# Graph layer with attention and experts: the edge loop with a gather ring of 8 and more steps of lead, x kept in DRAM

**Profile.** The page is one execution under the profiler, slowest core; times in us unless marked ns, Lnnn a source line. Parts: engine busy times, 40 slices in busy tenths (PEclk is TensorE's granted clock), DMA queues, the critical chain, the costliest instruction groups (busy, mean ns, idle before and its releaser), DMA issues. The chain is left out here.

```text
span 3672.6 us, 72940 instructions
## 1 busy us (share of the span) xinstructions
PE 2665.3 (73%) x17447; PEld 1860.7 (51%) x17448; DVE 2253.2 (61%) x5968; ACT 1118.1 (30%) x2612; POOL 2261.4 (62%) x2161
## 2 busy tenths in 40 slices
PE   4888864888888888887666666676673518999930
PEld 2444433555555555555555555555552516888830
DVE  5888876666666666676665666655557931111148
ACT  2333322444444444443222222222221101222200
POOL 2777754776777777777777777777776570000046
PEclk9999986999999999999888888878886558999965
DMA  4000002333333333333333333333332136677734
GB/s 134 29 29 29 29 19 80 100 97 96 98 95 99 97 102 99 98 99 90 103 103 101 103 103 102 102 101 101 103 102 49 60 127 214 226 237 228 238 120 137
DMA packets 270832, 392.84 MB, mean 107 GB/s; under 512 B 106830, under 2 KB 183148, under 8 KB 270678
## 3 DMA queue, kind: packets, MB, share of 16 engines
q0 software_dynamic: 91088, 256.16, 25.0%
q1 hardware_dynamic: 172230, 128.16, 11.8%
q10 hardware_dynamic: 7392, 7.34, 0.6%
HBM read 336.90 MB, written 56.17 MB: 107 GB/s over the span
## 5 line engine op out<-in xcount | busy, mean ns | idle before, releaser
L917 POOL DMA_INDIRECT rows_g<-node_rows,idx x1568 | 1629.4, 1039 | 605.1 <-issue 490.4
L1139 PE MATMUL p_m<-msg,sel 128*128 128x264 f32 x3520 | 1027.5, 442 | 0.3 <-issue 0.3
L1139 PEld LDWEIGHTS p_m<-msg,sel 128*128 128x128 f32 x3520 | 726.8, 217 | 122.5 <-issue 0.4
L1102 DVE TENSOR_TENSOR msg<-rows_g,msg 128x1024 f32<-128x1024 f32 x440 | 537.5, 1222 | 351.6 <-ACT msg L1011 350.1
L962 ACT COPY sel_t<-p_st 128x512 bf16<-128x512 bf16 x441 | 259.5, 588 | 779.2 <-POOLq L922 469.8
L1118 PE MATMUL p_st<-ident_bf,sel_bf 128*128 128x128 bf16 x1764 | 187.6, 234 | 424.8 <-DVE sel_bf L1029 421.6
L1029 DVE TENSOR_SCALAR sel_bf<-iota_bf,dst_t 128x128 bf16<-128x128 bf16 x1764 | 341.4, 291 | 192.1 <-issue 158.8
L955 ACT CAST sel<-sel_bf 128x512 f32<-128x512 bf16 x441 | 273.1, 619 | 477.3 <-PE p_m L1139 406.6
L1118 PEld LDWEIGHTS p_st<-ident_bf,sel_bf 128*128 128x128 bf16 x1764 | 108.5, 102 | 455.4 <-DVE sel_bf L1029 449.9
L1130 PEld LDWEIGHTS p_m<-adm_parts,sel_t 128*128 128x128 bf16 x5292 | 201.9, 98 | 241.0 <-issue 209.9
L1726 POOL DMA_DIRECT2D slot_y<-ysb x64 | 34.7, 542 | 463.8 <-DVE ysb L1716 463.8
(11 more groups left out here) (311 smaller groups left out, 3376.5 us busy)
## 6 DMA issues: line engine op xcount, KB each, us to landing
wa<-in_L_ffn_w_dram SPq DMA_DIRECT2D x64, 512.0 KB, 3.9
wb<-in_L_ffn_w_dram SPq DMA_DIRECT2D x64, 512.0 KB, 5.2
rows_g<-node_rows,idx POOLq DMA_INDIRECT x1568
xs<-slot_x SPq DMA_DIRECT2D x64, 256.0 KB, 3.2
slot_y<-ysb POOLq DMA_DIRECT2D x64, 256.0 KB, 4.4
bb<-in_L_ffn_b_dram SPq DMA_DIRECT2D x64, 128.0 KB, 5.2
qs<-qn_dram ACTq DMA_DIRECT2D x14, 512.0 KB, 3.7
node_rows<-row SPq DMA_DIRECT2D x50, 132.0 KB, 1.7
```

What stands on the lines that cost most here:

```text
L917: pool.indirect_dma_start(rows_g[:, j, u, :], None, node_rows, bass.IndirectOffsetOnAxis(ap=idx[j][:, u:u + 1], axis=0)).then_inc(gathered ...
L1102: dve.tensor_tensor(m4, g3[:, :, 0:D].rearrange("p u (h e) -> p u h e", h=H), msg[j % 2][:, :, D:ROW].unsqueeze(3).broadcast_to([P, TC, H, ...
L1139: mm = pe.matmul(p_m[j % 2][:, 0:ROW], sel[j % 2][:, u * P:(u + 1) * P], msg[j % 2][:, u, :], start=(u == 0), stop=(u == TC - 1))
```

**Starting point.**

| what | us |
|---|---|
| median time, 3 runs | 3681.17 |
| the profiled execution, its time | 3674.57 |
| its span | 3672.6 |
| GpSimd busy | 2261.4 (62%) |
| TensorE matmul busy | 2665.3 (73%) |
| VectorE busy | 2253.2 (61%) |
| ScalarE busy | 1118.1 (30%) |
| gathers of `rows_g`: 1568, mean 1039 ns | 1629.4 |
| idle of GpSimd before them | 605.1 |
| message product on VectorE: 440, mean 1222 ns | 537.5 |
| message sum on TensorE: 3520, mean 442 ns | 1027.5 |

**Computes.**

```python
xn = layernorm(x)
# graph attention (the edge loop)
xw = (xn @ W).reshape(N, 8, 32)
e = leaky_relu(a_src[src] + a_dst[dst], 0.2)
ex = exp(e - segment_max(e, dst)[dst])
out = segment_sum(xw[src] * (ex / segment_sum(ex, dst)[dst])[:, :, None], dst)
x = x + relu(out + bias) + mix(xn)         # mix: the query work
# experts
x = x + layernorm(h + top2_moe(h)) * gamma + beta   # h = layernorm(x)
```

**Change tried.** The ring has 8 slots in place of 4. SyncE waits for each gathered chunk and counts it; GpSimd did both before. VectorE waits for that count now, ScalarE no longer does. Selection runs three steps ahead of the message in place of one, turning and spreading two, the logits one; messages and selections have 4 buffers in place of 2. A gathered row carries 8 more values, the source logits times 0.2, so that leaky_relu becomes one addition of 16 columns and one maximum. x goes to DRAM in setup; the mix is added there, through a tile `xq` that ScalarE's queue loads and stores, and x is read back in five parts in the gating stage.

```diff
-R = 4
+R = 8
@@ gathers (GpSimd)
-                    if not (isinstance(ch, int) and ch == 0):
-                        k = (j - 1) % R
-                        pool.wait_ge(gathered[k], chunk_in(ch - 1, k))
-                        pool.sem_inc(chunks_in, 1)
@@ SyncE
+                def arrived(ch, j):
+                    sp.wait_ge(gathered[j], chunk_in(ch, j))
+                    sp.sem_inc(chunks_in, 1)
...
+                with sp.Fori(1, CHUNKS // R - 1) as i:
                     for j in range(R):
-                        body(i * R + j, j)
+                        arrived(i * R + j, j)
+                        fetch(i * R + R + j, j)
@@ ScalarE
                 def take_turned(s, j):
-                    need = act.value_load(need_row[0:1, bass.ds(s, 1)], min_val=1, max_val=CHUNKS)
-                    act.wait_ge(chunks_in, need)
                     act.wait_ge(sel_turned, s + 1)
...
+                def load_x(n):
+                    wait(act, x_stored, n * 16)
+                    act.dma_start(xq[:], x_res[...]).then_inc(x_loaded, 16)
...
-                    take_turned(s + 1, j + 1)
-                    wait(act, msg_summed, s - 1)
-                    act.wait_ge(logit_ready, s + 1)
-                    act.activation(msg[j % 2][:, :, D:ROW], lg[j % 2][:], ACT.Exp).then_inc(weight_ready, 1)
-                    widen(s + 1, j + 1)
+                    take_turned(s + 2, k + 2)
+                    widen(s + 2, k + 2)
+                    weights(s + 1, k + 1)
@@ VectorE
+                def logits(s, j):
+                    g = rows_g[:, bass.ds(slot_of(s), 1), :, :].rearrange("p a u f -> p (a u) f")
+                    need = dve.value_load(need_row[0:1, bass.ds(s, 1)], min_val=1, max_val=CHUNKS)
+                    dve.wait_ge(chunks_in, need)
+                    dve.wait_ge(dst_spread, s + 1)
+                    dve.tensor_tensor(lg2[j % 2][:], g[:, :, D:RG], p_e(j)..., ALU.add)
+                    dve.drain()
+                    wait(dve, weight_ready, s - 1)
+                    dve.tensor_tensor(lg[j % 2][:], lg2[j % 2][:, :, 0:H], lg2[j % 2][:, :, H:2 * H], ALU.max).then_inc(logit_ready, 1)
...
                 def body(s, k, n, last):
+                    select(s + 3, k + 3)
+                    logits(s + 1, k + 1)
                     if not (isinstance(s, int) and s < 2):
+                        accumulate(s - 2, k - 2, block_of(s - 2))
                     query(k, n, last)
+                    message(s, k)
@@ TensorE
-                    turn(s + 1, j + 1)
+                    b = block_of(s + 2)
+                    turn(s + 2, k + 2)
                     if not (isinstance(s, int) and s == 0):
-                        aggregate(s - 1, (j - 1) % R)
+                        aggregate(s - 1, k - 1)
+                    spread(s + 2, k + 2, b)
                     if n is not None:
                         query(n, k)
-                    spread(s + 1, j + 1, b)
@@ gating stage, SyncE
+                for ph in range(PHASES):
+                    sp.dma_start(resid[:, ph * TP:(ph + 1) * TP, :], x_res[...]).then_inc(resid_in[ph], 16)
```

More of the change, by code:

```diff
@@ L34 @@
 ROW = D + H
+RG = D + 2 * H
 V1 = C + 1
@@ L132, in ps, with sem @@
         return ctx.enter_context(nc.psum_tensor(name, shape, F32))
-    def sem(name, ctx=None):
-        return (ctx or top).enter_context(nc.semaphore(name))
+    given = []
+    def sem(name, ctx):
+        given.append(ctx.enter_context(nc.semaphore(name)))
+        return given[-1]
     with top:
-        node_rows = nc.dram_tensor("node_rows", (T * P, ROW), F32).ap()
+        node_rows = nc.dram_tensor("node_rows", (T * P, RG), F32).ap()
+        x_res = nc.dram_tensor("x_res", (TQ * P, D), F32).ap()
         qn_dram = nc.dram_tensor("qn_dram", (TQ * P, D), F32).ap()
@@ L188, in gps_layer @@
         setup = ExitStack()
+        resid = sb("resid", [P, T, D], ctx=setup)
         adm = sb("adm", [P, T, 2 * H], ctx=setup)
@@ L300, in _ @@
                                    pattern=[[-P, T]], channel_multiplier=-1)
-                for ap, vec, n in ((b_qkv, bqkv, 3 * D), (b_proj, bproj, D), (b_gnn, gnn_bias, D)):
+                for ap, vec, n in ((b_qkv, bqkv, 3 * D), (b_proj, bproj, D)):
                     pool.dma_start(ap[:], bcast_rows(vec, n)).then_inc(b_in, 16)
@@ L407, in gps_layer @@
             xt = [sb(f"xt{i}", [P, 2, P], ctx=c) for i in range(2)]
-            row = [sb(f"row{i}", [P, ROW], ctx=c) for i in range(2)]
+            row = [sb(f"row{i}", [P, RG], ctx=c) for i in range(2)]
             qk = [sb(f"qk{i}", [P, 2 * D], ctx=c) for i in range(2)]
@@ L453, in gps_layer @@
             q_out = [sem(f"q_out{i}", c) for i in range(2)]
+            x_out = sem("x_out", c)
             sums_ready = sem("sums_ready", c)
@@ L659, in body @@
                     sp.dma_start(qn_dram[bass.ts(t, P), :], qst[s][:]).then_inc(q_out[s], 16)
+                sp.dma_start(x_res[0:T * P, :].rearrange("(t p) f -> p t f", p=P), resid[:]).then_inc(x_out, 16)
                 pairs(sp, T, body)
+                sp.wait_ge(x_out, 16)
                 for s in range(2):
@@ L715, in _ @@
             def _(pool):
+                for old in done_with:
+                    pool.sem_clear(old)
                 pool.iota(ci[:], [[1, CHUNKS]], base=0, channel_multiplier=0).then_inc(chunk_nr, 1)
@@ L758, in _ @@
                 dve.drain()
-                dve.scalar_tensor_tensor(out=adm[:, :, H:2 * H], in0=shift[:], scalar=SLOPE, in1=shift[:], op0=ALU.mult, op1=ALU.max)
+                dve.scalar_tensor_tensor(out=shift[:], in0=shift[:], scalar=SLOPE, in1=shift[:], op0=ALU.mult, op1=ALU.max)
+                dve.drain()
+                dve.scalar_tensor_tensor(out=adm[:, :, H:2 * H], in0=adm[:, :, 0:H], scalar=SLOPE, in1=shift[:], op0=ALU.mult, op1=ALU.subtract)
+                dve.drain()
+                dve.tensor_tensor(adm[:, :, 0:H], adm[:, :, 0:H], shift[:], ALU.subtract)
                 dve.drain()
@@ L804, in gps_layer @@
             idx = [sb(f"idx{i}", [P, TC], I32, ctx=c) for i in range(R)]
[L805 to L808, removed]
+            rows_g = sb("rows_g", [P, R, TC, RG], ctx=c)
+            msg = [sb(f"msg{i}", [P, TC, ROW], ctx=c) for i in range(4)]
+            sel_bf = [sb(f"sel_bf{i}", [P, TC, P], BF16, ctx=c) for i in range(4)]
+            sel = [sb(f"sel{i}", [P, TC * P], ctx=c) for i in range(4)]
             sel_t = [sb(f"sel_t{i}", [P, TC * P], BF16, ctx=c) for i in range(2)]
+            lg2 = [sb(f"lg2_{i}", [P, TC, 2 * H], ctx=c) for i in range(2)]
             lg = [sb(f"lg{i}", [P, TC, H], ctx=c) for i in range(2)]
+            xq = sb("xq", [P, GT4, D], ctx=c)
             qs = sb("qs", [P, GT4, D], ctx=c)
@@ L821, in gps_layer @@
             q_in = sem("q_in", c)
+            x_loaded = sem("x_loaded", c)
+            mix_added = sem("mix_added", c)
+            x_stored = sem("x_stored", c)
             act_filled = sem("act_filled", c)
@@ L929, in _, with fetch @@
                         body(i * R + j, j, done[j])
-                pool.wait_ge(gathered[R - 1], chunk_in(CHUNKS - 1, R - 1))
-                pool.sem_inc(chunks_in, 1)
             @block.sync
             def _(sp):
-                def body(ch, j):
-                    if not (isinstance(ch, int) and ch < R):
-                        sp.wait_ge(gathered[j], chunk_in(ch - R, j))
+                def fetch(ch, j):
                     sp.dma_start(idx[j][:], src_pad[bass.ds(ch, 1), :].rearrange("a (p u) -> (a p) u", u=TC)).then_inc(idx_in[j], 16)
+                def arrived(ch, j):
+                    sp.wait_ge(gathered[j], chunk_in(ch, j))
+                    sp.sem_inc(chunks_in, 1)
                 for j in range(R):
-                    body(j, j)
-                with sp.Fori(1, CHUNKS // R) as i:
+                    fetch(j, j)
+                for j in range(R):
+                    arrived(j, j)
+                    fetch(R + j, j)
+                with sp.Fori(1, CHUNKS // R - 1) as i:
                     for j in range(R):
-                        body(i * R + j, j)
+                        arrived(i * R + j, j)
+                        fetch(i * R + R + j, j)
+                for j in range(R):
+                    arrived(CHUNKS - R + j, j)
             @block.scalar
@@ L953, in widen @@
                     act.wait_ge(sel_ready, s + 1)
-                    wait(act, msg_summed, s - 1)
-                    act.copy(sel[j % 2][:], sel_bf[j % 2][:].rearrange("p u d -> p (u d)")).then_inc(sel_wide, 1)
+                    wait(act, msg_summed, s - 3)
+                    act.copy(sel[j % 4][:], sel_bf[j % 4][:].rearrange("p u d -> p (u d)")).then_inc(sel_wide, 1)
                 def take_turned(s, j):
-                    need = act.value_load(need_row[0:1, bass.ds(s, 1)], min_val=1, max_val=CHUNKS)
-                    act.wait_ge(chunks_in, need)
                     act.wait_ge(sel_turned, s + 1)
@@ L962, in take_turned, with weights, store_x @@
```

(105 more changed lines are left out.)

18 lines of the change are left out of this document (10 added, 8 removed).

**Estimate beforehand.** The prediction took GpSimd's gathers to set the edge loop's pace, with the compute chain lagging in the first half. From 3681 us it took 85 us and added 8 us for reading x: 3604 us, range 3560 to 3660 us.

**After the run.** Change in run time: +0.96%.

The changed kernel takes 3720.22 us (median of 6 runs, 3718.61 to 3721.55) where the kernel before, run beside it, takes 3685.39 us (3679.83 to 3690.26). The ratio is 1.0096, 95% interval 1.0083 to 1.0109: slower by about 35 us. The profiled execution has a span of 3711.7 us, 39.1 us more than before.

The account below looks back on a forecast made before the run.

Parts of the forecast that it names:

- GpSimd's gathers set the pace of the second half: Edge loop from 1750 us on: 189 gathers start per 250 us, one per 1.32 us, GpSimd waiting only for its own issue.
- the first half would go faster by 85 us: Edge loop with query work mixed in: deeper ring and earlier logits and selection give compute slack, saving 85 us.
- GpSimd's 79.3 us of waiting for a slot: First half of the edge loop: GpSimd's waits for a free slot, nearly all of these 79.3 us to go.
- a ceiling of 120 us: First half of the edge loop: most that could go if its 748 gathers came every 1.32 instead of 1.48 us.
- longer gathers: First half of the edge loop: gathers of 1.07 us against 1.00 us, likely from denser VectorE work, expected to stay.
- the gathers of the second half would stay at 1.00 us: Second half of the edge loop: mean gather length of 1.00 us, taken as unchanged.
- strongest rival: Edge loop: new VectorE order or denser VectorE work lengthens 1568 gathers by 0.08 us, 125 us, ending near 3729 us; slower 0.09.
- reading x back, 8 us: Start of the gating stage: x read again, 29 us in all, only the first of five parts ahead of use; 8 us added.

**Why the prediction was wrong.**

The forecast was 3604 us (3560 to 3660 us), faster; measured were 3720 us, 35 us slower than the kernel before. Two steps failed: the first half of the loop, with the query work, did not get faster, and the gathers of the second half got longer.

**The main cause of the measured outcome.** VectorE's message product reads two tensors from SBUF, and a gather that GpSimd starts while it runs (more than 0.1 us behind its start) is held until 0.82 us after the product's end, up to 1 us longer than its 0.95 us. The change moved the product's start against the gathers' starts in the second half of the loop, where GpSimd sets the pace. Of the 232 products of that half, 132 started at most 0.2 us behind a gather's start before, where they do no harm; after, 17 do. Ahead of a gather by at most 0.2 us, where they cost the most, are 92 after and 46 before, and between the two 120 after and 51 before; in each kernel three start behind the last gather. The extra time of the gathers in that half, over 0.945 us each, went from 52 to 130 us, and the step there from 4.72 to 4.95 us. An extra VectorE operation of 0.29 us in front of the product, in the 232 steps of that half of the changed kernel, took the kernel from 3720 to 3682 us, which is the time before. With the product replaced in both kernels by an operation of the same length with one SBUF input, gathers took 0.95 us on average and the changed kernel was 54 us faster than its counterpart (3586 against 3639 us). VectorE's addition of a vector in SBUF held each of the 18 gathers that started inside it, and its addition of a PSUM tile, as long and with as much to write, none of 4. So the new pipeline is sound, and the collision takes all of its gain and 35 us more.

Why the product's start moved is read from the traces and was not tried. Before, GpSimd itself counted each chunk between two gathers, and from 1750 us on 133 of ScalarE's 219 copies, two operations ahead of the product, waited for that count, so that most products came at one place in GpSimd's sequence. After, SyncE counts, and 118 of 220 times VectorE's logits waited for that; from there on other work leads to the product.

The Trainium skill says this of the chip on its page "SBUF — State Buffer", section "SBUF: two separate sides": VectorE and GpSimd share a pair of SBUF ports, which an instruction of VectorE with two SBUF inputs takes for its whole length against a GpSimd instruction that reads SBUF, and whichever starts first has it while the other waits. The traces agree in one direction only: a gather, which reads its indices from SBUF, takes 0.94 us when it starts 0.11 us ahead of the product and 1.94 us when it starts 0.10 us behind it, and the one-input sum of 1.22 us holds none. But the product that starts 0.11 us behind a running gather takes 1.22 us all the same; it does not wait for the gather's end.

**Right: GpSimd's gathers set the pace of the second half.** In each of the two pipelines that half followed the length of the gathers. In the changed kernel a step took 4.95 us at 1.11 us a gather, 4.79 us at 1.07 us with the short delay, and 4.37 us at 0.95 us with the one-input sum; in the kernel before it took 4.83 us at 1.05 us with a delay of 0.69 us, 4.72 us at 1.01 us, and 4.52 us at 0.95 us. At 0.95 us the new pipeline's step is 0.15 us shorter.

**Wrong: the first half would go faster by 85 us.** The reasoning was that GpSimd's 79.3 us of waiting for a slot would go, that the compute engines would get slack, and that the gathers of that half, one per 1.48 us, would come near the other half's one per 1.32 us: a ceiling of 120 us. By its own rows 52 us of that ceiling are longer gathers (0.07 us for each of 748), which it let stay, so that 68 us were left and 85 us were taken. The wait fell only to 56.6 us and the step from 5.33 to 5.31 us, and step 208 came 2 us earlier. A ring that is twice as deep lets GpSimd run ahead (some 7.4 chunks at step 200 for 3.9, with chunks spread evenly over the steps), but a wait for a slot is a sign that the consumer is slower; it does not make the consumer faster. The 3.5 chunks more of lead, four gathers of 1.41 us each, are worth some 20 us later, once. The forecast took its ceiling from the gathers' pace in the other half and never looked at what a step of compute costs here.

What holds a step at 5.31 us was tried from two sides. Halving the message sum on TensorE left it at 5.31 us, though TensorE was busy for 206 instead of 221 of 250 us; cutting the query squares on ScalarE from 0.60 to 0.39 us brought 0.19 us. What the trace shows is that VectorE did get slack and spent it again. Between 1000 and 1700 us its waits for other engines fell from 144 to 75 us, and its idle time at issue rose from 60 to 146 us. The largest part of that, 89.3 us, is a gap of some 0.65 us a step in front of the sum into `acc`: in the new order the load of the block number (0.31 us) stands there, with hardly anything to run beside it. The kernel before had 2.5 us of such idle time there. VectorE's own sequence takes 4.17 us in steps without heavy query work, 1.2 us of it in such gaps. That this sequence is the larger part of the 5.31 us is read from the trace and was not tried by taking the gaps out.

**Wrong: the gathers of the second half would stay at 1.00 us.** The mean was taken as given, though it was 0.95 us plus collisions even then: 96 gathers of that half were longer than 0.985 us before, 198 after. The forecast named a longer gather as its strongest rival, 0.08 us more each and 3729 us. The measured growth is 67.3 / 1568 = 0.043 us each, about half. That the kernel still came close to 3729 us is luck: the gain of 85 us that the rival was set against was not there. Of the two reasons that the rival gave, the new order on VectorE is the right one, by where it puts the product. Denser VectorE work was not the reason: VectorE is busy for 2247.5 us after and 2253.2 us before, and more work on it, well placed, made the kernel faster.

**Mis-sized: reading x back, 8 us.** The forecast added 8 us behind the loop for x, which now comes from DRAM. From the last product to the end of the kernel it is 871.5 us after and 873.8 us before.

**What to carry to other kernels.**

Where GpSimd issues gathers all the time, look at where the long ones stand against VectorE's operations with two SBUF inputs: the minimum against the mean of a row (0.94 against 1.04 us here) tells what collisions and other hold-ups cost, and a change of order elsewhere can move them without changing any engine's load. A wait for a buffer says that the consumer is behind, so before a deeper ring is priced, measure how long the consumer's step is with the buffer always there. When the order of an engine's work is changed, look at where its register loads come to stand: beside a long operation most of their time was hidden here, and with hardly anything beside them they left gaps of 0.65 us. To test a suspected collision, shift one side by a few tenths of a microsecond, or give it the same length without the shared resource.

**What the runs showed of the hardware that was not expected.**

Where VectorE's product starts against GpSimd's gathers, by some tenths of a microsecond, was worth about 1% of a kernel of 3.7 ms: 0.29 us of added VectorE work in 232 steps saved 38 us.

The hold-up goes one way. A gather that starts 0.10 us behind the product is held until 0.81 us after its end; a product that starts 0.11 us behind a gather takes its usual 1.22 us.

TensorE's granted clock in the second half fell to 0.50, the lower level of 1.2 GHz, when the message sum was halved: TensorE had been busy for 140 of 250 us there. In the changed kernel itself it was 0.80 on average, with 163 of 250 us busy. The step took 4.95 us either way, because the gathers set it.
